# Affine instructions between exps, side blocks emptied in their own step, max fills ahead of score matmuls

### What does this kernel compute?

```python
x = x + _L0_attn_ref(_layernorm(x, axis=-1), Wq, Wk, Wv, Wo)   # softmax(q k^T / 4, causal) v, then Wo
x = x + _L0_ffn_ref(_layernorm(x, axis=-1), rhs)               # int8 rows x int8 columns, int32 sums
# _L0_ffn_ref:
lhs_scale = _absmax_scale(lhs, (2,))
q_lhs = jnp.clip(jnp.round(lhs / lhs_scale), -127, 127).astype(jnp.int8)
acc = jax.lax.dot_general(q_lhs, q_rhs, (((2,), (0,)), ((), ())), preferred_element_type=jnp.int32)
return acc.astype(jnp.float32) * lhs_scale * rhs_scale
```

### What does the change do?

ScalarE issues its affine instructions one at a time behind a named exp of a step (slots 0 to 3), where they stood together behind the last exp; the rows' normalisation and quantisation are split, so that "rows", "scaled" and "quant" have places of their own, and they no longer share a step. VectorE's table names the fill behind which each side operation stands; "add", "quantT" and "finish", which empty side blocks, now stand in the step in which TensorE writes the block, where they stood a step later. TensorE issues the max fill of a quarter ahead of its score matmul instead of behind it. AHEAD goes from 8 to 7.

```diff
@@ -88,7 +88,7 @@
 
 
 FILLS_AT = [4, 3, 3, 2, 4, 3, 4, 3, 4, 2, 5, 2]
-AHEAD = 8
+AHEAD = 7
 EARLY = sum(FILLS_AT[AHEAD:])
 assert sum(FILLS_AT) == NF and NF % RING == 0 and len(FILLS_AT) == NC
 
@@ -121,31 +121,38 @@
 
 
 
+LAST_SLOT = 9
 VECTOR_SIDE = {
-    2: [("stats", 0), ("stats", 1), ("stats", 2), ("stats", 3)],
-    3: [("stats", 4), ("stats", 5), ("stats", 6), ("stats", 7)],
-    4: [("aggr", 0), ("aggr", 1)], 5: [("sums", 1)], 6: [("shift", 0)], 10: [("scale", 1)],
-    16: [("add", 0), ("row_stats", 0), ("row_stats", 1)], 17: [("row_aggr", 0)],
-    19: [("shift_rows", 0), ("add", 1), ("row_stats", 2), ("row_stats", 3)], 20: [("row_aggr", 1)],
-    22: [("add", 2), ("row_stats", 4), ("row_stats", 5), ("amax", 0), ("row_scale", 0)],
-    23: [("shift_rows", 1), ("row_aggr", 2)],
-    25: [("add", 3), ("row_stats", 6), ("row_stats", 7), ("amax", 1), ("row_scale", 1)],
-    26: [("shift_rows", 2), ("quantT", 0), ("row_aggr", 3)],
-    28: [("amax", 2), ("row_scale", 2), ("shift_rows", 3)], 29: [("finish", 0), ("sums", 0)],
-    31: [("quantT", 1), ("amax", 3), ("row_scale", 3)], 34: [("scale", 0)], 35: [("finish", 1)],
-    36: [("quantT", 2)], 38: [("finish", 2)], 40: [("quantT", 3)], 42: [("finish", 3)],
+    2: [(0, "stats", 0), (1, "stats", 1), (2, "stats", 2), (2, "stats", 3)],
+    3: [(0, "stats", 4), (0, "stats", 5), (1, "stats", 6), (1, "stats", 7)],
+    4: [(0, "aggr", 0), (1, "aggr", 1)], 5: [(0, "sums", 1)], 6: [(0, "shift", 0)], 11: [(0, "scale", 1)],
+    15: [(LAST_SLOT, "add", 0)],
+    16: [(0, "row_stats", 0), (1, "row_stats", 1), (2, "row_aggr", 0)],
+    18: [(3, "add", 1)],
+    19: [(0, "shift_rows", 0), (0, "row_stats", 2), (1, "row_stats", 3), (2, "row_aggr", 1)],
+    21: [(LAST_SLOT, "add", 2)],
+    22: [(0, "shift_rows", 1), (1, "row_stats", 4), (2, "row_stats", 5), (3, "amax", 0), (4, "row_scale", 0)],
+    23: [(0, "row_aggr", 2)], 24: [(3, "add", 3)],
+    25: [(0, "row_stats", 6), (1, "row_stats", 7), (LAST_SLOT, "quantT", 0)],
+    26: [(0, "amax", 1), (1, "row_scale", 1), (2, "shift_rows", 2), (2, "row_aggr", 3)],
+    28: [(0, "shift_rows", 3), (3, "finish", 0)], 29: [(0, "sums", 0)],
+    30: [(0, "amax", 2), (1, "row_scale", 2), (3, "quantT", 1)],
+    34: [(0, "amax", 3), (1, "row_scale", 3), (3, "finish", 1)],
+    35: [(0, "scale", 0), (LAST_SLOT, "quantT", 2)], 37: [(LAST_SLOT, "finish", 2)],
+    39: [(LAST_SLOT, "quantT", 3)], 41: [(LAST_SLOT, "finish", 3)],
 }
 VECTOR_SIDE = {at(t): x for t, x in VECTOR_SIDE.items()}
 
 
 SCALAR_SIDE = {
-    7: [("norm", 0), ("norm", 1)], 8: [("norm", 2), ("norm", 3)], 9: [("norm", 4), ("norm", 5)],
-    10: [("norm", 6), ("norm", 7)],
-    21: [("rows", 0)], 24: [("quant", 0), ("rows", 1)], 27: [("quant", 1), ("rows", 2)],
-    30: [("quant", 2), ("rows", 3)], 33: [("quant", 3)],
+    7: [(1, "norm", 0), (2, "norm", 1)], 8: [(1, "norm", 2), (2, "norm", 3)], 9: [(1, "norm", 4), (2, "norm", 5)],
+    10: [(1, "norm", 6), (2, "norm", 7)],
 }
+for j_ in range(4):
+    SCALAR_SIDE[21 + 4 * j_] = [(1, "rows", 2 * j_), (2, "rows", 2 * j_ + 1)]
+    SCALAR_SIDE[24 + 4 * j_] = [(0, "scaled", 2 * j_), (1, "scaled", 2 * j_ + 1), (2, "quant", j_)]
 SCALAR_SIDE = {at(t): x for t, x in SCALAR_SIDE.items()}
-POOL_SIDE = {5: [("power", 0)], 18: [("power2", 0)], 21: [("power2", 1)], 24: [("power2", 2)], 27: [("power2", 3)],
+POOL_SIDE = {5: [("power", 0)], 18: [("power2", 0)], 21: [("power2", 1)], 25: [("power2", 2)], 27: [("power2", 3)],
              30: [("join", 0)], 36: [("join", 1)], 39: [("join", 2)], 43: [("join", 3)]}
 POOL_SIDE = {at(t): x for t, x in POOL_SIDE.items()}
 ROPE_OPS = 7
@@ -651,6 +658,8 @@
                         bf, gf = (b, gf) if gf < GROUPS else (b + 1, gf - GROUPS)
 
                         for i in range(GH):
+                            for f in fills[i:i + 1]:
+                                max_scores(bf, gf, f)
                             if nxt is not None:
                                 key_scores(*nxt, i)
                             if i >= GH - 2:
@@ -659,8 +668,6 @@
                                     if (i == GH - 1) == (kind == "mx"):
                                         side_wait(kind, n, element, GROUPS * b + g + 1)
                                     side(kind, n, body.use(g, kind, n), [i - GH + 2])
-                            for f in fills[i:i + 1]:
-                                max_scores(bf, gf, f)
 
                         if ci > 0:
                             values(b, g, ci - 1)
@@ -754,26 +761,37 @@
                 nc.scalar.activation(xt[:, s, :], xt[:, s, :], ACT.Identity, bias=shift[:, s:s + 1],
                                      scale=rstd[:, s:s + 1]).then_inc(xn_ready, 1)
 
-            def normalise_rows(n, j):
-
-                act.wait_ge(shift2_ready, 4 * n + j + 1)
-                if positive(5 * (4 * n + j)):
-                    act.wait_ge(rows_step, 5 * (4 * n + j))
-                for s in range(2):
-                    k = 2 * j + s
-                    nc.scalar.activation(xn2[:, s, :], res[:, k, :], ACT.Identity, bias=shift2[:, k:k + 1],
-                                         scale=rstd2[:, k:k + 1]).then_inc(rows_step, 1)
+            def normalise_rows(n, k):
+
+                j, s = divmod(k, 2)
+                if s == 0:
+                    act.wait_ge(shift2_ready, 4 * n + j + 1)
+                    if positive(5 * (4 * n + j)):
+                        act.wait_ge(rows_step, 5 * (4 * n + j))
+                nc.scalar.activation(xn2[:, s, :], res[:, k, :], ACT.Identity, bias=shift2[:, k:k + 1],
+                                     scale=rstd2[:, k:k + 1]).then_inc(rows_step, 1)
+
+            def scale_to_int8(n, k):
+                j, s = divmod(k, 2)
+                if s == 0:
+                    act.wait_ge(scale_step, 3 * (4 * n + j + 1))
+                nc.scalar.activation(xn2[:, s, :], xn2[:, s, :], ACT.Identity, bias=magic[:, 0:1],
+                                     scale=row_inv[:, s:s + 1]).then_inc(rows_step, 1)
 
             def quantise(n, j):
-
-                t = 5 * (4 * n + j)
-                act.wait_ge(scale_step, 3 * (4 * n + j + 1))
-                for s in range(2):
-                    nc.scalar.activation(xn2[:, s, :], xn2[:, s, :], ACT.Identity, bias=magic[:, 0:1],
-                                         scale=row_inv[:, s:s + 1]).then_inc(rows_step, 1)
-                act.wait_ge(rows_step, t + 4)
+                act.wait_ge(rows_step, 5 * (4 * n + j) + 4)
                 nc.scalar.activation(quant_8[j % 2][:, :, :], xn2[:, :, :], ACT.Identity, bias=magic[:, 1:2])\
                     .then_inc(rows_step, 1)
+
+            def affine(body, kind, n):
+                if kind == "norm" and body.ahead:
+                    normalise(body.b + 1, n)
+                elif kind == "rows" and body.tail:
+                    normalise_rows(body.b - 1, n)
+                elif kind == "scaled" and body.tail:
+                    scale_to_int8(body.b - 1, n)
+                elif kind == "quant" and body.tail:
+                    quantise(body.b - 1, n)
 
             place_group = [0]
 
@@ -781,14 +799,17 @@
                 b = body.b
                 for g in range(GROUPS):
                     for ci in range(NC):
-                        exps(b, g, ci, range(0, 2))
-                        if ci == 2 and g > 0:
-                            copy_o(b, g - 1, 1)
-                        elif ci == 2 and body.tail:
-                            copy_o(b - 1, GROUPS - 1, 1)
-                        if ci == 6:
-                            copy_o(b, g, 0)
-                        exps(b, g, ci, range(2, GH))
+                        for i in range(GH):
+                            exps(b, g, ci, [i])
+                            if i == 1 and ci == 2 and g > 0:
+                                copy_o(b, g - 1, 1)
+                            elif i == 1 and ci == 2 and body.tail:
+                                copy_o(b - 1, GROUPS - 1, 1)
+                            if i == 1 and ci == 6:
+                                copy_o(b, g, 0)
+                            for slot, kind, n in SCALAR_SIDE.get((g, ci), []):
+                                if slot == i:
+                                    affine(body, kind, n)
 
                         gs, cs = (g, ci - 1) if ci > 0 else (g - 1, NC - 1)
                         if gs >= 0:
@@ -796,14 +817,6 @@
                                 if kind in BY_SCALAR:
                                     place_group[0] = (gs + 1) % GROUPS
                                     empty(kind, n, body.use(gs, kind, n), b + 1, GROUPS * b + gs + 1)
-                        for kind, n in SCALAR_SIDE.get((g, ci), []):
-                            if kind == "norm" and body.ahead:
-                                normalise(b + 1, n)
-                            elif kind == "rows" and body.tail:
-                                normalise_rows(b - 1, n)
```

(20 more changed lines are left out.)

### Where does the old version spend its time?

How to read it: one execution, slowest core, us unless ns; L and a number is a source line. 1 busy time by engine, 2 the same in 40 slices (tenths; PEclk the granted TensorE clock), 3 DMA queues, 4 the chain that set the end, 5 groups by cost and what they waited for, 6 DMA issues and landing times.

```text
span 1539.2 us, 30193 instructions
## 1 busy us (share of the span) xinstructions
PE 1243.8 (81%) x7925; PEld 544.5 (35%) x8064; DVE 997.8 (65%) x1960; ACT 894.1 (58%) x1985; POOL 795.2 (52%) x822
## 2 busy tenths in 40 slices
PE   4369998898888888888887988888888988989754
PEld 2123333343433334343333433333343433434212
DVE  6477665767666766767666676576757686677604
ACT  2107665757556675666656575575755666666743
POOL 3682828374561928447291654718375381921212
PEclk9789999999999999999999999999999999999986
DMA  3356273634527164551735346271554527261121
GB/s 129 86 111 94 66 114 94 120 78 79 115 82 140 46 105 103 100 115 51 123 102 103 90 74 120 79 136 52 93 108 96 110 60 130 74 130 16 38 56 50
DMA packets 108310, 141.28 MB, mean 92 GB/s; under 512 B 18160, under 2 KB 70640, under 8 KB 108144
## 3 DMA queue, kind: packets, MB, share of 16 engines
q1 hardware_dynamic: 105072, 138.73, 43.1%
q10 hardware_dynamic: 3072, 0.53, 0.2%
HBM read 78.38 MB, written 34.60 MB: 73 GB/s over the span
## 4 chain that ended last, share of the span: by engine, by line
PE 48%; issue 11%; DVE 11%; ACT 9%; SPq 7%; DMA 6%; POOL 5%; ACTq 2%; DVEq 0%; POOLq 0%
PE o_bank L561 12%; PE scores L544 11%; PE max_bank L579 9%; PE side_bank L598 6%; DVE maxima L834 4%; ACT probs L708 4%; SPq L388 4%; PE side_bank L613 4%; PE side_bank L603 3%; DMA stack_q<-no_max 3%; PE max_bank L576 3%; ACT xn L772 2%; POOL parts L1107 2%; DVE ff_out L948 1%; DVE res L896 1%
## 5 line engine op out<-in xcount | busy, mean ns | idle before, releaser
L834 DVE TENSOR_REDUCE maxima<-max_bank 128x1 f32<-128x512 f32 (+4 forms) x1248 | 759.7, 644 | 455.7 <-PE max_bank L579 398.0
L708 ACT ACTIVATE probs<-scores 128x512 f32<-128x512 f32 (+3 forms) x1536 | 672.9, 492 | 433.5 <-PE scores L544 356.5
L544 PE MATMUL scores<-stack_q,stack_k 128*128 128x512 bf16 (+3 forms) x1460 | 476.7, 332 | 79.7 <-ACT probs L708 58.3
L1132 POOL TENSOR_SCALAR_AFFINE_SELECT probs<-probs 128x512 f32<-128x512 f32 x256 | 165.8, 648 | 555.2 <-ACT probs L708 554.3
L579 PE MATMUL max_bank<-stack_k,stack_q 128*128 128x512 bf16 (+3 forms) x1473 | 437.7, 334 | 8.1 <-DVE maxima L834 5.0
L561 PE MATMUL o_bank<-probs,v_unit 128*32 128x512 f32 (+3 forms) x3072 | 333.3, 507 | 15.8 <-POOL probs L1132 8.3
L544 PEld LDWEIGHTS scores<-stack_q,stack_k 128*128 128x128 bf16 x1536 | 149.5, 99 | 387.5 <-ACT probs L708 254.6
L576 PE MATMUL max_bank<-mask,ident_b 128*128 128x128 bf16 (+2 forms) x736 | 182.8, 248 | 59.7 <-DMA stack_q<-no_max 29.6
L579 PEld LDWEIGHTS max_bank<-stack_k,stack_q 128*128 128x128 bf16 x1536 | 151.6, 100 | 107.9 <-DVE maxima L834 28.7
L576 PEld LDWEIGHTS max_bank<-mask,ident_b 128*128 128x128 bf16 x736 | 72.9, 99 | 143.2 <-DVE maxima L834 75.8
L561 PEld LDWEIGHTS o_bank<-probs,v_unit 128*32 128x32 f32 x3072 | 61.5, 109 | 132.7 <-issue 76.6
(11 more groups left out here) (78 smaller groups left out, 1084.8 us busy)
## 6 DMA issues: line engine op xcount, KB each, us to landing
stack_q<-q_scratch SPq DMA_DIRECT2D x192, 128.0 KB
stack_k<-k_scratch SPq DMA_DIRECT2D x192, 128.0 KB
q_scratch<-parts SPq DMA_DIRECT2D x32, 384.0 KB, 2.6
k_scratch<-parts SPq DMA_DIRECT2D x32, 384.0 KB, 2.5
xt<-x SPq DMA_DIRECT2D x8, 1024.0 KB, 5.8
swapped<-raw_q SPq DMA_DIRECT2D x64, 128.0 KB, 4.9
swapped<-raw_k SPq DMA_DIRECT2D x64, 128.0 KB, 2.2
attn<-o_raw SPq DMA_DIRECT2D x128, 64.0 KB
```

What stands on the lines that cost most here:

```text
L544: nc.tensor.matmul(scores[step % RING][:, 0:w], stack[1][g][:, i, P * kb:P * (kb + 1)], stack[0][g][:, i, q0:q0 + w], start=True, stop=Tru ...
L708: nc.scalar.activation(probs[ci % PROB_TILES][:, i, 0:w], scores[step % RING][:, 0:w], ACT.Exp, scale=float(DK) ** -0.5).then_inc(exp_done, 1)
L834: nc.vector.tensor_reduce(maxima[:, part, qb, h0:h0 + heads], bank, AX.X, ALU.max)\
L1132: nc.gpsimd.affine_select(out=block_, in_=block_, compare_op=ALU.is_ge, fill=zero, base=0, pattern=[[0, GH], [1, P]], channel_multiplier=-1)\
```

### How long did it take before?

| what | before |
| --- | --- |
| time, median of 3 runs | 1544.14 us (1538.02 to 1544.98) |
| time of the profiled execution | 1541.68 us |
| its span | 1539.2 us |
| TensorE matmul, busy | 1243.8 us (81%) |
| VectorE, busy | 997.8 us (65%) |
| ScalarE, busy | 894.1 us (58%) |
| GpSimd, busy | 795.2 us (52%) |
| TensorE's mean granted clock | 0.953 of full speed |

### What happened to the run time?

Slower: a run takes 4.7% more time than it did.

The kernel became slower: 1613.26 us against 1542.93 us. The ratio is 1.0467, with a 95% interval of 1.0443 to 1.0492.

The account below looks back on a forecast made before the run. TensorE, busy 147.91 of 175 us, was taken as the bound. Winning 9 us an element less 3.5 us gave net 5.5, 38 us in seven; a third given back left 26 us less than 1544: 1518 us, range 1492 to 1550.

Parts of the forecast that it names:

- so this wait grows by about 3.5 us: First max fill of group 2 waiting for its stack load: starts a step earlier, load does not move; about 3.5 us.
- 9 us an element: TensorE's waits: 3 us from exps, 4 us from VectorE's finish, 2 us from eight shorter emptyings.
- a third of its net gain: Of 38 us net in seven elements, a third returned to waits that come forward, leaving 26 us.
- 21 were predicted: Score matmuls waiting for exps: affine instructions issued singly between exps starve the three-bank ring less; 3 us an element.
- 42 were predicted: Side matmuls waiting for VectorE: blocks emptied in their own step; 4 us an element, plus 2 us for shorter emptyings.
- six elements in 1,000 us: Element count in the profile's wait rows, taken from the L618 wait coming six times, once an element.
- 7.7 us of waits for exps an element: Score matmuls' waits for exps before the change: 46.4 us in all, 7.7 an element; 3 us of it to be won.
- The strongest way to a slower kernel: Pauses return, nothing won, stack wait costs full step and slower clock: 4 us in seven elements, 1572 us; slower 0.19.
- pauses that return as ring waits: Score matmuls' pauses behind runs of affine instructions come back as waits for the ring of three banks; nothing won.

### Why was the prediction wrong?

The prediction was 1518 us, in a range of 1492 to 1550, and faster; measured were 1613.26 us.

**The main cause.** The change moves the first max fill of each later group (the matmuls whose maxima VectorE takes) one step earlier, AHEAD 7 for 8, while SyncE's transfers that bring that group's stack of q and k start no earlier. TensorE runs its program in order, so it stands still until they land, and VectorE and ScalarE with it. The change with AHEAD 8, all else kept, took 1518.61 us; the change with AHEAD 7 and the stack loads issued earlier took 1537.55 us, and that order of transfers with AHEAD 8 1517.63 us, so that it wins only where the loads are late. AHEAD 7 alone made the kernel before 52.2 us slower (1592.16 against 1539.95).

**The step that failed: "so this wait grows by about 3.5 us" was the whole price of AHEAD 7.** The prediction saw one wait, that of the first max fill of group 2 for its stack load, and took it to grow by nearly a step in each of seven elements, some 25 us in all. With the other parts of the change in place AHEAD 7 cost 94.7 us (1613.26 against 1518.61). The wait that it named was sized well: 10.3 us in five waits before, a mean of 2.1, and 4.7 to 6.1 us in the change, a mean of 5.4 between 350 and 1420 us. What failed is that the price held nothing else. Three things were missing.

First, a second load became late. The load of the next element's group 0 showed no wait in the trace before, and the prediction put nothing for it and gave no reason. It had about one step of room (a step is 180.5 / 48 = 3.8 us). In the trace before, SyncE issues the last four pieces of that load (start, duration, what):

```profile
737.95 2.54 SPq L391 DMA_DIRECT2D stack_q<-no_max  x4
```

They end at 740.49 us. In the change these pieces end at 587.06 us, and the fill that needs them starts at 592.04, about 5 us later:

```profile
584.51 2.55 SPq L398 DMA_DIRECT2D stack_q<-no_max  x4
```

If landing took 5 us before too, an estimate, the load was there at 745.5 us. The fill that needed it started here, on TensorE:

```profile
749.09 0.27 PE L576 MATMUL max_bank<-mask,ident_b 128*128 128x256 bf16 x1
```

That leaves 3.6 us, about a step, and AHEAD 7 used it up. In the change the first fill of group 0 (the first row) waits as well as that of group 2 (the second row); SyncE's next load tells them apart, group 1's stack behind group 0's and the residual behind group 2's:

```profile
592.04 0.39 PE L583 MATMUL max_bank<-mask,ident_b 128*128 128x256 bf16 x1 [8.07 <-DMA stack_q<-no_max]
...
682.48 0.39 PE L583 MATMUL max_bank<-mask,ident_b 128*128 128x256 bf16 x1 [5.33 <-DMA stack_q<-no_max]
```

The six waits for group 0 between 350 and 1420 us are 6.4 to 8.1 us each, and 42.7 of the 69.5 us that TensorE waits there for stack loads. They are not AHEAD's alone: in the kernel before with AHEAD 7 and no other edit they were 0.8 to 2.4 us between 350 and 1350 us. The new tables, with AHEAD 8 and the old order of fills, already made TensorE wait 0.5 to 1.6 us for this load, probably because their steps are shorter. So the same AHEAD 7 cost 52.2 us on the kernel before and 90.3 us on the tables (1593.01 against 1502.74 us).

Second, the waits fed one another. The rows of the maxima, two transfers of 8 KB that the score matmuls need beside q and k, go out by ScalarE's queue; when SyncE has begun its next stack load well before them, they land late. These are SyncE's first issues of such a load in the change, and ScalarE's of the rows:

```profile
596.90 2.74 SPq L395 DMA_DIRECT2D stack_q<-q_scratch  x6
...
600.88 1.22 ACTq L755 DMA_DIRECT2D stack_q<-max_rows  x2
```

Issued 4.0 us behind the start of the load, a transfer took 7.89 us to land; in the two other cases on the chain they were issued 3.2 and 4.5 us behind it and took 10.17 and 9.20 us. In the kernel before, rows that were issued 0.7 us behind the start of a load (750.96 and 750.24 us) landed within 4.3 us. Between 350 and 1350 us of the kernel before the median was 2.0 us and the longest 4.4. TensorE waited 31.6 us for these rows instead of 2.9. A load that starts earlier does the same as a TensorE that comes later: with the loads issued earlier and AHEAD 8, TensorE waited 23.2 us for the rows, against 2.9 with AHEAD 8 and the old order of transfers. The Trainium skill, page "DMA: Bandwidth & Descriptors", section "Issuing engines are not separate DMA queues", says that transfers started by different engines run on the same 16 DMA engines and interleave. The trace agrees in so far as ScalarE's transfer slows while SyncE's load is under way; no run here shows whether the shared bandwidth or the order of completions delays it.

Third, TensorE is slower after the long waits. These rows of its timeline in the change are the first score matmul of 512 columns after the wait of 8.07 us, and one 8 us later:

```profile
592.44 0.63 PE L551 MATMUL scores<-stack_q,stack_k 128*128 128x512 bf16 x1
...
600.59 0.38 PE L551 MATMUL scores<-stack_q,stack_k 128*128 128x512 bf16 x1
```

The same matmul takes 0.63 us and then 0.38. The busy time of the same stretches by engine (PE first), with the granted clock as the first number behind POOL's:

```profile
584.00:592.00 8.00, 0.00 (x0) 0.00 (x0) 1.59 (x6) 0.00 (x0) 0.20 (x1) 0.75 0.81 97
592.00:597.00 5.00, 4.96 (x21) 2.63 (x25) 1.54 (x3) 3.66 (x8) 0.00 (x0) 0.73 0.40 93
598.00:606.00 8.00, 7.57 (x50) 3.09 (x49) 3.67 (x7) 5.15 (x14) 0.64 (x1) 1.00 1.04 144
```

TensorE was idle from 584 to 592 us. Its granted clock was 0.50 of full speed from 592 to 594 us, a mean of 0.73 over the 5 us after the wait, and 1.00 from 598 to 606 us. It was also 0.50 in the 2 us behind the next three waits for stacks (5.33, 6.54 and 6.11 us) and behind a wait of 3.88 us for the rows, and 1.00 behind waits for the rows of 0.30, 1.61 and 1.66 us. The Trainium skill, page "TensorE: Matmul & The Clock Gate", section "Part 1: The HAM clock gate (the "warmup" mystery)", names two levels, 1.2 and 2.4 GHz, with the lower one after idling; the trace agrees, with 0.50 and 1.00 of full speed and 0.63 against 0.38 us. Over the whole run this shows in the page's busy times, first of the change, then of the change with AHEAD 8, both with all 8064 matmuls:

```profile
PE 1299.4 (81%) x8064; PEld 566.3 (35%) x8064; DVE 996.7 (62%) x1960; ACT 884.5 (55%) x1985; POOL 790.4 (49%) x822
```

```profile
PE 1259.4 (83%) x8064; PEld 549.2 (36%) x8064; DVE 995.1 (66%) x1960; ACT 882.6 (58%) x1985; POOL 790.2 (52%) x822
```

The same matmuls take 1299.4 - 1259.4 = 40.0 us longer, at a mean granted clock of 0.925 instead of 0.954. The spans of these two executions are 100.1 us apart (1613.0 and 1512.9), so the other 60.1 us are idle time. The waits for stack loads and for the maxima's rows grew by 80.0 us (48.3 to 128.3); other waits shrank while TensorE stood still, the value matmuls' wait for GpSimd's mask for one, from 30.6 to 13.6 us.

**The tables: right in mechanism and nearly in size.** The prediction took 9 us an element, 63 in seven, from the waits for exps and for emptied side blocks, and gave a third of its net gain back; for the tables by themselves that is 42 us. The new tables alone, with the old order of fills and AHEAD 8, took 1502.74 us, 37.2 less than the kernel before. The waits of score matmuls for exps fell by 30.2 us (58.3 to 28.1; 21 were predicted), and those of the side matmuls of the loop for VectorE's emptyings by 40.5 (49.4 to 8.9, the sum over "add", "quantT" and "finish"; 42 were predicted). Of these 70.7 us about half came back: the wait of the value matmuls for GpSimd's mask grew by 32.1 us, and the waits for stack loads by 6.3. ScalarE's table and VectorE's were not tried apart. The prediction counted six elements in 1,000 us where there are 5.5 (180.5 us each), so its 7.7 us of waits for exps an element should have been 8.4; that changes little. With AHEAD 7 the tables win nothing: 1593.01 us with them, 1592.16 without, both with the old order of fills.

**A term that the prediction did not have: the fills ahead of the score matmuls.** They cost 15.9 us at AHEAD 8 (1518.61 against 1502.74 us) and 20.3 at AHEAD 7 (1613.26 against 1593.01). At AHEAD 8 the matmuls are busy as long with them as without (1259.4 and 1259.8 us), so the cost is waiting: the waits for stack loads grew by 9.5 us, those of fills for VectorE's maxima by 15.9 (21.9 to 37.8) and those of value matmuls for ScalarE's copy by 12.3 (6.4 to 18.7), and the wait for GpSimd's mask shrank by 9.8. Why these waits grow was not tried apart.

**The other side.** The strongest way to a slower kernel was named as pauses that return as ring waits, nothing won, and the stack wait with its full step and a slower clock, 4 us in each of seven elements, 1572 us. The pauses did not return (the wait for exps is 36.5 us in the change, 58.3 before), but the stack wait, the slower clock and, at AHEAD 7, tables that win nothing are what came. The sum was still too small by 41 us, because it too had one wait in an element instead of two, and not the rows of the maxima.

Put in one after the other, the parts are 37.2 us won by the tables, 15.9 lost by the order of fills and 94.7 lost by AHEAD, together 73.4 us lost. They add up by construction; the measured 70.3 us differ from that because the kernel before took 1542.93 us beside the change and 1539.95 beside the parts.

### What carries over to other kernels?

When a change makes an engine ask for transferred data earlier, list every transfer whose start does not move, and for each the time between its landing and the first use; a transfer that shows no wait in the profile can have less room than the shift. In a program that runs in order, such a wait can cost more than itself: here the rows of the maxima then fell behind the next load, and TensorE's granted clock was lower after the long waits. Price the shift at every transfer that it reaches, and not only at the one whose wait the profile shows. Parts of one change should be timed apart: here two tables won 37 us, and one number lost 95.

### What did the runs show of the hardware?

A transfer of 8 KB issued by ScalarE landed in a median of 2.0 us and at most 4.4 between 350 and 1350 us of the kernel before, and in up to 10.2 us in the change, where SyncE had begun a stack load (twelve pieces of 128 KB and four of 4 KB) 3.2 to 4.5 us earlier. After an idle time of 8.07 us, TensorE's matmuls of 512 bf16 columns took 0.63 us instead of 0.38, at a granted clock of 0.50 in the first 2 us and a mean of 0.73 over the first 5.
